# Normalising the source rows on ScalarE instead of VectorE in one stage of a graph network kernel, and moving one addition to the next stage

## The chip, the cores and the metric

One core of a Trainium2 chip runs the whole program. The metric is the device time in microseconds (us) of one execution, as the median of several runs. Engine names are those of the profile: PE is TensorE's matmul row and PEld its weight loads, DVE is VectorE, ACT is ScalarE, POOL is GpSimd, SP is SyncE, which here only issues DMAs.

## The reference, cut to what matters

Four graph layers run one after the other over 100,000 nodes of 96 features, with 25,000 edges sorted by target. Each layer normalises x per row (`_layernorm`) and applies a ReLU. The change touches the third layer:

```python
h = jnp.maximum(_layernorm(x, axis=-1), 0.0)
x = x + _L2_gnn_ref(h, edge_index, edge_attr_4, ...)

def _L2_gnn_ref(x, edge_index, edge_attr, ...):
    def _mlp(h, W, b, gamma, beta):
        h = jax.nn.relu(h @ W + b)
        mu = jnp.mean(h, axis=0)
        var = jnp.mean(jnp.square(h - mu), axis=0)
        return gamma * (h - mu) * jax.lax.rsqrt(var + EPS) + beta
    node_feat = _mlp(x, W_node, b_node, g_node, beta_node)
    edge_feat = _mlp(edge_attr, W_edge, b_edge, g_edge, beta_edge)
    row, col = (edge_index[0], edge_index[1])
    message = jnp.concatenate([x[row], x[col], edge_feat], axis=1)
    message = _mlp(message, W_msg, b_msg, g_msg, beta_msg)
    agg = jax.ops.segment_sum(message, col, num_segments=node_feat.shape[0])
    return agg + node_feat
```

## The kernel before, in words

The edges are cut into 200 tiles of 125 and worked on in 50 groups of 4 tiles (`GT`), 500 edges a group (`GE`). Each stage is a block in which every engine runs its own program: a software pipeline (`pipeline`) that calls `step(at)` once per group, and inside a step works on the group `at` and on groups some steps back (`at.back(k)`). Engines run their own program strictly in the order written; between engines there are counting semaphores. `ready(eng, sem, at)` waits until the group's own count is there, `free(eng, sem, at, ring)` until the group `ring` places earlier has given its buffer back, `landed` for a DMA.

The **message stage** (from L1546) takes the source rows of a group, gathered into `X` by POOL, and the target rows, which already lie in `U` (edge_rows in the profile). In the step of a group, in this order:

- DVE: copies the indices for a later gather, compares targets (`same_target`), adds half a block of node rows (`add_rows`, first half), takes the statistics of the 8 row sets (`stats_both`), counts a group of three steps back (L1751), adds the second half of the node rows, normalises all 8 row sets into `C` (`apply_both`: two subtractions of 125x384 and one product of 125x768), and computes the base of the group two steps back from PSUM (L1763), adds the row of constants (L1765) and the target rows (L1767).
- ACT: turns the group of one step back into `HT` (L1638), scales a node block (L1630, `affine_of`), takes the root for the statistics (L291), then `RT` of two steps back (L1647), `RN` of three steps back (L1652) and last the copy of the sums of three steps back into `U` (L1657).
- PE: first half of a node block's transposes (L1673, `turn_rows`), transposes of `C` into `pT` (L1684), second half of the node block (L1673 again), then for two steps back `pF` (L1693) and `pR` (L1697 to L1699), for three steps back the transposes `pN` (L1706) and the sums `pU` (L1714).
- SP: loads and stores, among them the node block f (L1603), loaded after the wait of L1596 for the second half of `add_rows` of two steps back.

48 node blocks ride along in this stage, one per group. The **carries' stage** (from L1800) then puts together the sums that cross tile borders. There DVE adds the second half of 50 node blocks (L1919) and for each group takes `tot.add` (L958), a product (L1929), four fused products (L1933) and the final addition (L1935), whose result SP stores (L1843), and POOL scatters (L1871). SP's step waits in L1841 for L1935 of two groups back, then stores, and only in its next step issues the next loads.

Of the kernel before, what the change touches and what calls it, by code (L numbers as in the profile page):

```python
# [8 lines left out]
ALU = mybir.AluOpType  # L9
ACT = mybir.ActivationFunctionType  # L10

D = 96
EP = 125
GT = 4
# [97 lines left out]
def ready(eng, sem, at):  # L112

    eng.wait_ge(sem, at.n + 1)
# [19 lines left out]
def build(nc, A, out):  # L134
# [33 lines left out]
    with ctx:  # L168
# [3 lines left out]
        def pb(name, shape, c):  # L172
            return c.enter_context(nc.psum_tensor(name, shape, F32))
# [1340 lines left out]
        def gather_src(pool, X, table, idx, s_staged, s_done, s_gat):  # L1514
# [10 lines left out]
                                                bass.IndirectOffsetOnAxis(ap=idx[at.slot][:, u:u + 1], axis=0)).then_inc(s_gat[at.slot], 16)  # L1525
            pipeline(pool, GR, 0, step)

        def stats_both(v, me, T, at, src_rows):

            one = lambda u: src_rows[:, u, :] if u < GT else U[:, bass.ds(GT * at.n + u - GT, 1), 0:D].rearrange("p a d -> p (a d)")  # L1530
            T.stats(v, me, one, EP, 2 * GT)
# [14 lines left out]
        with ExitStack() as c:  # L1546
# [8 lines left out]
            ROW = [sb(f"l2_row{k}", [EP, GE], I32, c) for k in range(R)]  # L1555
            idx = [sb(f"l2_idx{k}", [EP, GT], I32, c) for k in range(R)]
            norm = [Norm(f"l2{k}", c, EP, 2 * GT) for k in range(2)]
            pT = pb("l2_pt", [D, 2, 512], c)
            pR = pb("l2_pr", [D, 512], c)
            pN = pb("l2_pn", [EP, 512], c)  # L1560
# [22 lines left out]
            with nc.Block() as block:  # L1583
# [32 lines left out]

                @block.gpsimd
                def _(pool):
                    gather_src(pool, X, x2, idx, s_staged, s_c, s_gat)

                @block.scalar
                def _(act):
                    def affine_of(at, i):
                        if len(blocks(at)) > i:
                            b = blocks(at)[i]
                            P, G = shape(b)
                            landed(act, s_ft, b)
                            if not (b.fixed and b.n < 2):
                                act.wait_ge(s_ot, half_done(b, 1) - 4)
                            act.activation(FA[b.pair()][:, 0:G, 0:P], FT[b.slot][:, 0:G, 0:P], ACT.Identity,  # L1630
                                           bias=node_ac[:, 1:2], scale=node_ac[:, 0:1]).then_inc(s_fa, 1)

                    def step(at):
                        o = at.back(1)
                        if is_item(o, GR):
                            ready(act, s_t, o)
                            free(act, s_r, o, 2)
                            act.activation(HT[o.pair()][0:D, :, :], pT[:, :, 0:GE], ACT.Relu).then_inc(s_h, 1)  # L1638
                        affine_of(at, 0)
                        if is_item(at, GR):  # L1640
                            norm[at.pair()].root(act, half_count(at), EP, 2 * GT)
                        o = at.back(2)
                        if is_item(o, GR):
                            ready(act, s_r, o)
                            free(act, s_rs, o, 2)
                            free(act, s_n, o, 2)
                            act.activation(RT[o.pair()][:, :], pR[:, 0:GE], ACT.Relu, bias=msg_bias[:, :]).then_inc(s_rr, 1)  # L1647
                        o = at.back(3)
                        if is_item(o, GR):
                            ready(act, s_n, o)  # L1650
                            free(act, s_u, o, 1)
                            act.activation(RN[:, :, 0:D], by_tile(pN), ACT.Copy).then_inc(s_nc, 1)  # L1652
                        affine_of(at, 1)
                        if is_item(o, GR):
                            ready(act, s_u, o)
                            ready(act, s_b, o)
                            act.activation(U[:, bass.ds(GT * o.n, GT), 0:D + 1], by_tile(pU, D + 1), ACT.Copy).then_inc(s_uc, 1)  # L1657
                    pipeline(act, GR, 3, step)

                @block.tensor  # L1660
                def _(pe):
                    pe.wait_ge(s_one, 3)

                    def turn_rows(at, i, h):
                        if len(blocks(at)) > i:
                            b = blocks(at)[i]
                            P, G = shape(b)
                            g0, n = halves(G)[h]
                            ready(pe, s_fa, b)
                            if h or not (b.fixed and b.n == 0):  # L1670
                                pe.wait_ge(s_o, half_done(b, h) - 1)
                            for g in range(n):
                                last = pe.transpose(pO[0:P, g * D:(g + 1) * D], FA[b.pair()][:, g0 + g, 0:P], ident[0:D, 0:D])  # L1673
                            last.then_inc(s_ot, 1)

                    def step(at):
                        o = at.back(1)
                        turn_rows(o, 0, 0)
                        if is_item(o, GR):
                            ready(pe, s_c, o)  # L1680
                            free(pe, s_h, o, 1)
                            for h in range(2):
                                for u in range(GT):
                                    last = pe.transpose(pT[:, h, u * EP:(u + 1) * EP], C[o.pair()][:, h * GT + u, :], ident[0:EP, 0:EP])  # L1684
                            last.then_inc(s_t, 1)
                        turn_rows(at.back(1), 0, 1)
                        o = at.back(2)
                        if is_item(o, GR):
                            k = o.pair()
                            ready(pe, s_h, o)  # L1690
                            free(pe, s_b, o, 1)
                            for u in range(GT):
                                last = pe.matmul(pF[:, u * D:(u + 1) * D], HT[k][:, 1, u * EP:(u + 1) * EP], Wnode[:, :], start=True, stop=True)  # L1693
                            last.then_inc(s_f, 1)
                            landed(pe, s_efl, o)
                            free(pe, s_rr, o, 1)
                            pe.matmul(pR[:, 0:GE], Wmsg[:, 0, :], HT[k][0:D, 0, :], start=True, stop=False)  # L1697
                            pe.matmul(pR[:, 0:GE], Wmsg[:, 1, :], HT[k][0:D, 1, :], start=False, stop=False)
                            pe.matmul(pR[:, 0:GE], Wc[:, :], EF[o.slot][:, :], start=False, stop=True).then_inc(s_r, 1)  # L1699
                        turn_rows(at.back(1), 1, 0)  # L1700
                        o = at.back(3)
                        if is_item(o, GR):
                            ready(pe, s_rr, o)
                            free(pe, s_nc, o, 1)
                            for u in range(GT):
                                last = pe.transpose(pN[:, u * D:(u + 1) * D], RT[o.pair()][:, u * EP:(u + 1) * EP], ident[0:D, 0:D])  # L1706
                            last.then_inc(s_n, 1)
                        turn_rows(at.back(1), 1, 1)
                        if is_item(o, GR):
                            ready(pe, s_nc, o)  # L1710
                            ready(pe, s_same, o)
                            free(pe, s_uc, o, 1)
                            for u in range(GT):
                                last = pe.matmul(pU[:, u * (D + 1):(u + 1) * (D + 1)], S[o.slot][:, u, :], RN[:, u, :], start=True, stop=True)  # L1714
                            last.then_inc(s_u, 1)
                    pipeline(pe, GR, 3, step)

                @block.vector
                def _(v):
# [18 lines left out]
                    def step(at):  # L1738
# [12 lines left out]
                            v.bn_stats(r_stats[:, bass.ds(o.n, 1), :].rearrange("p a s -> p (a s)"), RT[o.pair()][:, :]).then_inc(s_rs, 1)  # L1751
                        add_rows(at.back(1), 0, 1)
                        if is_item(at, GR):
                            apply_both(v, me, norm[at.pair()], at, X[at.slot], C[at.pair()], s_t, s_c)
                        add_rows(at.back(1), 1, 0)
                        o = at.back(2)
                        if is_item(o, GR):
# [3 lines left out]
                            to = B[o.slot][:, :, :]  # L1761
                            row = lambda j: affine[0:EP, j:j + 1, :].to_broadcast([EP, GT, D])
                            me.done(v.scalar_tensor_tensor(to, by_tile(pF), 0.0, row(0), ALU.max, ALU.mult))  # L1763
                            me.settle()
                            me.done(v.tensor_tensor(to, to, row(1), ALU.add))  # L1765
                            me.settle()
                            v.tensor_tensor(to, to, U[:, bass.ds(GT * o.n, GT), 0:D], ALU.add).then_inc(s_b, 1)  # L1767
                        add_rows(at.back(1), 1, 1)
# [31 lines left out]
        with ExitStack() as c:  # L1800
# [20 lines left out]
            with nc.Block() as block:  # L1821
# [86 lines left out]
                def _(v):  # L1908
# [12 lines left out]
                    def step(at):  # L1921
# [3 lines left out]
                        if is_item(o, GR):  # L1925
# [5 lines left out]
                            landed(v, s_kp, o)  # L1931
                            for u in range(GT):
                                me.done(v.scalar_tensor_tensor(W[k][:, u, :], affine[0:EP, 3, :], T[k][:, u, D:D + 1], W[k][:, u, :], ALU.mult, ALU.add))  # L1933
                            me.settle()
                            v.tensor_tensor(U[:, bass.ds(GT * o.n, GT), 0:D], KP[o.slot][:, :, :], W[k][:, :, :], ALU.add).then_inc(s_x3, 1)  # L1935
                    pipeline(v, GR, 1, step, me)
# [244 lines left out]
```

## Time and profile before

| | before |
|---|---|
| median of 3 runs | 3823.99 us (3817.24 to 3842.75) |
| the profiled execution | 3844.71 us, of which its span is 3843.0 us |
| mean granted TensorE clock | 0.793 of full speed |
| busy share of the span | PE 70%, DVE 73%, ACT 40%, POOL 62% |

All rows of the profile come from the one profiled execution, which is 20.7 us above the median. Busy shares are averages over stages that differ much; the two stages of the change take up some 880 us of the span.

### The profile page before, as it was taken

The numbers are of one execution on the slowest core, as the hardware profiler recorded it, in microseconds if no ns is written. First come the engines' busy times: TensorE is split into PE (matmuls) and PEld (weight loads), VectorE is DVE, ScalarE is ACT, GpSimd is POOL, SyncE is SP. The second block draws the span as 40 slices with busy tenths as digits, with TensorE's granted clock in tenths as the row PEclk, the third lists the DMA queues.
The fourth block names the chain that finished last, engine by engine and source line by source line (L and its number), as shares of the span: only waits on it lengthen the run. The fifth ranks groups of instructions, "written<-read, shape, count | busy, mean of one in ns | idle before, by whom it ended". The sixth has DMA issues, their size and how long they took to land. (4 is left out here: it accounts for less than half of the span.)

```text
span 3843.0 us, 68774 instructions
## 1 busy us (share of the span) xinstructions
PE 2679.5 (70%) x16255; PEld 2067.9 (54%) x16255; DVE 2821.0 (73%) x10751; ACT 1552.5 (40%) x3221; POOL 2373.4 (62%) x1826
## 2 busy tenths in 40 slices
PE   6668888774999688888887677783444278886332
PEld 1256777663666565565654455553333277776221
DVE  8868888874788699999997799883444388885332
ACT  0012222221445588888886344441111066663000
POOL 3587777776888677774322555543556555552787
PEclk9877888876777799999998799995555588886555
DMA  9556666667333477777764677765777532221222
GB/s 320 163 104 129 132 130 132 123 118 67 78 77 71 143 226 219 222 223 211 208 202 142 183 221 225 214 180 162 205 208 207 151 81 73 74 74 36 61 62 46
DMA packets 575757, 566.81 MB, mean 147 GB/s; under 512 B 409420, under 2 KB 465158, under 8 KB 574851
## 3 DMA queue, kind: packets, MB, share of 16 engines
q1 hardware_dynamic: 359425, 393.50, 36.7%
q0 software_dynamic: 185600, 85.32, 13.1%
q10 hardware_dynamic: 30594, 86.60, 6.6%
q14 instruction: 106, 0.87, 0.1%
q8 instruction: 32, 0.52, 0.1%
HBM read 344.66 MB, written 259.93 MB: 157 GB/s over the span
## 5 line engine op out<-in xcount | busy, mean ns | idle before, releaser
L536 POOL DMA_INDIRECT x_table<-l_tot,l_to x200 | 403.8, 2019 | 127.1 <-DMA x_table<-l_tot,l_to 66.8
L1283 POOL DMA_INDIRECT edge_rows<-x_table,dst_i x200 | 242.7, 1214 | 282.3 <-SPq L1255 195.0
L1871 POOL DMA_INDIRECT out_dram<-edge_rows,end_i x200 | 239.1, 1196 | 246.1 <-issue 156.1
L1524 POOL DMA_INDIRECT l_x<-x_table,l_idx x200 | 254.0, 1270 | 218.6 <-issue 188.1
L639 PEld LDWEIGHTS l_plook<-deg_h,l_hot 128*125 128x125 f16 x3200 | 322.0, 154 | 96.9 <-issue 96.6
L639 PE MATMUL l_plook<-deg_h,l_hot 128*125 128x196 f16 x3200 | 331.0, 272 | 45.3 <-DVE l_sq L764 31.1
L1524 POOL DMA_INDIRECT l_x<-out_dram,l_idx x200 | 245.8, 1229 | 181.3 <-issue 173.5
L518 POOL DMA_INDIRECT l_x<-in_x_dram,dst_i x200 | 249.9, 1249 | 141.1 <-DMA l_x<-in_x_dram,dst_i 76.7
L967 POOL DMA_INDIRECT out_dram<-l3b_o,l3b_idx x200 | 241.9, 1210 | 117.6 <-issue 112.7
L1359 PE MATMUL n_pt<-ident,n_c 128*96 128x128 f32 x1566 | 208.9, 277 | 128.2 <-ACT n_c L1337 123.9
L1337 ACT ACTIVATE n_c<-n_x,n_shift,n_rstd 128x96 f32<-128x96 f32 (+1 forms) x783 | 290.1, 458 | 11.5 <-DVEq L1434 11.5
L1032 POOL DMA_INDIRECT l_x<-x_table,l_idx x200 | 250.0, 1250 | 69.2 <-issue 51.3
L1270 POOL DMA_INDIRECT agg_table<-edge_rows,end_i x200 | 238.2, 1191 | 80.8 <-issue 76.8
L951 PE MATMUL l2b_pcar<-l2b_car,l2b_side 2*125 2x97 f32 x400 | 98.3, 422 | 246.9 <-DMA l2b_car<-carry_table 245.7
L1359 PEld LDWEIGHTS n_pt<-ident,n_c 128*96 128x96 f32 x1566 | 170.1, 129 | 154.5 <-ACT n_c L1337 99.7
L651 PE MATMUL l_ptot<-l_msg,l_same 125*125 125x96 f32 x1000 | 162.7, 335 | 121.3 <-ACT l_msg L591 121.3
L1384 PEld LDWEIGHTS n_pz<-WsT,n_h 97*128 97x128 f32 x1566 | 208.2, 194 | 53.5 <-issue 2.7
L951 PEld LDWEIGHTS l2b_pcar<-l2b_car,l2b_side 2*125 2x125 f32 x400 | 87.5, 321 | 260.2 <-DMA l2b_side<-side_table 204.0
L1919 DVE TENSOR_TENSOR n2b_x<-n2b_po,n2b_x 128x384 f32<-128x384 f32 (+1 forms) x100 | 55.1, 556 | 234.1 <-PE n2b_po L1897 231.7
L951 PE MATMUL l3b_pcar<-l3b_car,l3b_side 1*125 1x104 f32 x400 | 99.5, 425 | 178.9 <-DVE l3b_t L958 168.6
L651 PEld LDWEIGHTS l_ptot<-l_msg,l_same 125*125 125x125 f32 x1000 | 153.7, 246 | 129.1 <-ACT l_msg L591 78.8
L1294 ACT ACTIVATE n_h<-n_pt 96x512 f32<-96x512 f32 (+1 forms) x392 | 208.7, 584 | 17.8 <-PE n_pt L1359 17.2
(280 smaller groups left out, 7526.1 us busy)
## 6 DMA issues: line engine op xcount, KB each, us to landing
n_x<-x_table SPq DMA_DIRECT2D x145, 384.0 KB, 3.2
x_table<-in_x_dram SPq DMA_DIRECT2D x16, 2343.8 KB
n_ag<-agg_table SPq DMA_DIRECT2D x97, 384.0 KB
x_table<-n_x SPq DMA_DIRECT2D x97, 384.0 KB
f_table<-n_f ACTq DMA_DIRECT2D x97, 384.0 KB, 3.8
agg_table<-zeros ACTq DMA_DIRECT2D x48, 768.0 KB, 4.7
l_row<-in_dst_dram SPq DMA_DIRECT2D x101, 244.1 KB
n2b_ft<-f_table SPq DMA_DIRECT2D x49, 384.0 KB
```

The costliest lines, as they stand in the source:

```text
L518: pool.indirect_dma_start(X[:, t, :], None, A["x"], bass.IndirectOffsetOnAxis(ap=dst_i[:, t:t + 1], axis=0)).then_inc(s_gat[g % R], 16)
L536: pool.indirect_dma_start(x1, bass.IndirectOffsetOnAxis(ap=to[g % R][:, u:u + 1], axis=0), TOT[g % R][:, u, :], None, compute_op=ALU.add). ...
L639: last = pe.matmul(plook[0:EP, u, k * LH:(k + 1) * LH], H[:, k, j, u * EP:(u + 1) * EP], deg_h[:, s, j, :], start=(j == 0 and s == 0), sto ...
L651: last = pe.matmul(ptot[k][:, i * D:(i + 1) * D], S[k][:, tri(j) + i * EP:tri(j) + (i + 1) * EP], MSG[k][:, j, :], start=(j == i), stop=(j ...
L951: last = pe.matmul(self.pcar[k][:, u * self.w:(u + 1) * self.w], self.side[at.slot][0:self.n, u * EP:(u + 1) * EP], self.car[at.slot][0:se ...
L967: pool.indirect_dma_start(table, bass.IndirectOffsetOnAxis(ap=idx[at.slot][:, u:u + 1], axis=0), rows[at.slot][:, u, :], None, bounds_chec ...
L1032: pool.indirect_dma_start(X[at.slot][:, u, :], None, x1, bass.IndirectOffsetOnAxis(ap=idx[at.slot][:, u:u + 1], axis=0)).then_inc(s_gat[at ...
L1283: pool.indirect_dma_start(U[:, t, 0:D], None, x2, bass.IndirectOffsetOnAxis(ap=dst_i[:, t:t + 1], axis=0)).then_inc(s_xd, 16)
L1337: last = act.activation(C1[T][0:P, g, :], X[o.slot][0:P, g, :], ACT.Relu, bias=shift[T][0:P, g:g + 1], scale=norm[T].rstd[0:P, g:g + 1])
L1359: last = pe.transpose(p[:, g // 4, (g % 4) * P:(g % 4 + 1) * P], C[at.pair()][0:P, g, :], ident[0:P, 0:P])
L1524: pool.indirect_dma_start(X[at.slot][:, u, :], None, table, bass.IndirectOffsetOnAxis(ap=idx[at.slot][:, u:u + 1], axis=0)).then_inc(s_gat ...
L1871: pool.indirect_dma_start(out, bass.IndirectOffsetOnAxis(ap=end_i[:, t:t + 1], axis=0), U[:, t, 0:D], None, bounds_check=top, oob_is_err=F ...
```

## The change

In the message stage, DVE normalises only the four sets of target rows (`apply_half`). It also computes `shift`, minus mean times reciprocal root, for the four sets of source rows, and signals `s_m`. ACT then normalises the source rows in four activations (`src_half`), which stand at the end of ACT's step, and signals `s_ca`. PE's transposes of `C` wait for `s_ca` beside `s_c`; POOL's gather waits for `s_ca` in the place of `s_c`. The addition of the row of constants (L1765) leaves the message stage and is done in the carries' stage.

```diff
+        def apply_half(v, me, T, at, C, shift, s_t, s_m, s_ca, s_c, reciprocal):
+            free(v, s_ca, at, 2)
+            if reciprocal:
+                T.invert(v, me, half_count(at), EP, 2 * GT)
+            else:
+                v.wait_ge(T.root_ready, half_count(at))
+            me.done(v.scalar_tensor_tensor(shift[at.pair()][:, :], T.mean[:, 0:GT], -1.0, T.rstd[:, 0:GT], ALU.mult, ALU.mult))
+            me.settle()
+            v.sem_inc(s_m, 1)
+            free(v, s_t, at, 2)
+            over = lambda what: what[:, GT:2 * GT].rearrange("p (u a) -> p u a", a=1).to_broadcast([EP, GT, D])
+            me.done(v.tensor_tensor(C[:, GT:2 * GT, :], U[:, bass.ds(GT * at.n, GT), 0:D], over(T.mean), ALU.subtract))
+            me.settle()
+            v.tensor_tensor(C[:, GT:2 * GT, :], C[:, GT:2 * GT, :], over(T.rstd), ALU.mult).then_inc(s_c, 1)
+            ready(v, s_c, at)
+
+        def src_half(act, T, at, X, C, shift, s_t, s_m, s_ca):
+            ready(act, s_m, at)
+            free(act, s_t, at, 2)
+            for u in range(GT):
+                last = act.activation(C[:, u, :], X[:, u, :], ACT.Identity, bias=shift[at.pair()][:, u:u + 1], scale=T.rstd[:, u:u + 1])
+            last.then_inc(s_ca, 1)
...
-                    gather_src(pool, X, x2, idx, s_staged, s_c, s_gat)
+                    gather_src(pool, X, x2, idx, s_staged, s_ca, s_gat)
...
                             act.activation(U[:, bass.ds(GT * o.n, GT), 0:D + 1], by_tile(pU, D + 1), ACT.Copy).then_inc(s_uc, 1)
+                        if is_item(at, GR):
+                            src_half(act, norm[at.pair()], at, X[at.slot], C[at.pair()], shift, s_t, s_m, s_ca)
...
                             ready(pe, s_c, o)
+                            ready(pe, s_ca, o)
...
-                            apply_both(v, me, norm[at.pair()], at, X[at.slot], C[at.pair()], s_t, s_c)
+                            apply_half(v, me, norm[at.pair()], at, C[at.pair()], shift, s_t, s_m, s_ca, s_c, True)
...
                             me.done(v.scalar_tensor_tensor(to, by_tile(pF), 0.0, row(0), ALU.max, ALU.mult))
                             me.settle()
-                            me.done(v.tensor_tensor(to, to, row(1), ALU.add))
-                            me.settle()
                             v.tensor_tensor(to, to, U[:, bass.ds(GT * o.n, GT), 0:D], ALU.add).then_inc(s_b, 1)
...
                                 me.done(v.scalar_tensor_tensor(W[k][:, u, :], affine[0:EP, 3, :], T[k][:, u, D:D + 1], W[k][:, u, :], ALU.mult, ALU.add))
                             me.settle()
+                            me.done(v.tensor_tensor(W[k][:, :, :], W[k][:, :, :], affine[0:EP, 1:2, :].to_broadcast([EP, GT, D]), ALU.add))
+                            me.settle()
                             v.tensor_tensor(U[:, bass.ds(GT * o.n, GT), 0:D], KP[o.slot][:, :, :], W[k][:, :, :], ALU.add).then_inc(s_x3, 1)
```

## Rows read from the trace of the kernel before

**Rows 1.** Windows of message and carries' stage: us, busy per engine (instructions), clock, DMA.

```profile
2200.00:2560.00 360.00, 282.59 (x1659) 195.87 (x1659) 322.52 (x982) 157.23 (x236) 198.37 (x158) 0.94 0.76 221
2640.00:3035.00 395.00, 162.96 (x759) 141.81 (x759) 174.10 (x425) 57.97 (x47) 229.60 (x192) 0.50 0.72 205
```

**Rows 2.** One line of each stage: count, ns min/median/max, first and last start.

```profile
L1767 DVE TENSOR_TENSOR l_base<-l_base,edge_rows x50: 557/558/561, 2155.5 to 2590.6; 125x384 f32<-125x384 f32 x50
L1929 DVE TENSOR_TENSOR l2b_w<-l2b_t,affine x50: 557/558/560, 2630.6 to 3035.9; 125x384 f32<-125x384 f32 x50
```

**Rows 3.** Groups by form, 2200 to 2560: count, busy us, mean ns, idle before.

```profile
L1542 DVE TENSOR_TENSOR l_c<-l_c,l_rstd 125x768 f32<-125x768 f32 x39 | 37.4, 958 | 1.3
L1765 DVE TENSOR_TENSOR l_base<-l_base,affine 125x384 f32<-125x384 f32 x40 | 22.3, 558 | 1.4
L1540 DVE TENSOR_TENSOR l_c<-l_x,l_mean 125x384 f32<-125x384 f32 x39 | 21.8, 558 | 2.2
L276 DVE SCALAR_TENSOR_TENSOR l_w<-l_w,l_both 125x8 f32<-125x8 f32 x39 | 6.5, 167 | 1.3
```

**Rows 4.** Waits, 2200 to 2560 (SP's own too): us in total, times, longest.

```profile
ACT n_fa L1630 <- DMA n_ft<-f_table: 62.1, 32, 3.2
PE n_po L1673 <- DVE n_x L1736: 47.5, 39, 2.7
...
SPq L247 <- DVE n_x L1736: 48.0, 35, 5.2
```

**Rows 5.** Timeline of PE and ACT in one group: start, duration, instruction, idle before.

```profile
2358.70 0.55 PE L1673 MATMUL n_po<-ident,n_fa 96*128 96x96 f32 x4 [1.50 <-DVE n_x L1736]
...
2362.48 0.57 PE L1706 MATMUL l_pn<-ident,l_rt 96*125 96x96 f32 x4
2362.68 0.67 ACT L1647 ACTIVATE l_rt<-l_pr,msg_bias 96x500 f32<-96x500 f32 x1 [1.08 <-PE l_pr L1699]
2363.26 0.48 ACT L1652 ACTIVATE l_rn<-l_pn 125x384 f32<-125x384 f32 x1
...
2363.79 1.11 PE L1714 MATMUL l_pu<-l_rn,l_same 125*125 125x97 f32 x8 [0.73 <-ACT l_rn L1652]
2364.74 0.49 PE L1673 MATMUL n_po<-ident,n_fa 96*128 96x96 f32 x4
2365.03 0.50 ACT L1657 ACTIVATE edge_rows<-l_pu 125x388 f32 x1 [1.30 <-PE l_pu L1714]
2365.07 1.02 PE L1684 MATMUL l_pt<-ident,l_c 125*96 125x125 f32 x8
...
2367.20 0.55 PE L1673 MATMUL n_po<-ident,n_fa 96*128 96x96 f32 x4 [1.12 <-DVE n_x L1736]
```

**Rows 6.** Timeline of ACT in the second layer's stage: four activations of one group.

```profile
1006.73 1.53 ACT L1047 ACTIVATE l_c<-l_x,l_shift,l_rstd 125x96 f32<-125x96 f32 x4
```

**Rows 7.** Timeline of PE after two pauses, and one later step.

```profile
2349.68 0.55 PE L1673 MATMUL n_po<-ident,n_fa 96*128 96x96 f32 x4 [2.37 <-DVE n_x L1736]
...
2385.37 0.55 PE L1673 MATMUL n_po<-ident,n_fa 96*128 96x96 f32 x4 [1.80 <-DVE n_x L1736]
...
2390.84 0.57 PE L1706 MATMUL l_pn<-ident,l_rt 96*125 96x96 f32 x4
```

**Rows 8.** Windows behind those two pauses (columns as in the first group).

```profile
2350.50:2353.50 3.00, 3.00 (x13) 1.49 (x13) 2.73 (x12) 1.43 (x2) 2.42 (x2) 1.00 0.58 136
...
2387.00:2390.00 3.00, 3.00 (x5) 0.94 (x4) 2.79 (x8) 1.08 (x2) 2.39 (x3) 0.50 0.68 173
```

**Rows 9.** Carries' stage: SP's wait, 2640 to 3035, and the block store's issue.

```profile
SPq L247 <- DVE edge_rows L1935: 119.9, 47, 5.0
...
L1850 SPq DMA_DIRECT2D out_dram<-n2b_x x50: 521/1972/3786, 2633.2 to 3038.5; - x50
```

More of the change, by code:

```diff
@@ L1557, in build @@
             norm = [Norm(f"l2{k}", c, EP, 2 * GT) for k in range(2)]
+            shift = [sb(f"l2_shift{k}", [EP, GT], c=c) for k in range(2)]
+            s_m, s_ca = sem("l2_scales_ready"), sem("l2_src_normed")
             pT = pb("l2_pt", [D, 2, 512], c)
```

## The prediction

> **What bounds the kernel now.** I began with the windows of the two stages, to see which engine is near its limit where the change is made. In the message stage DVE is busy 322.5 of 360 us, PE 282.6 and ACT 157.2, at a granted clock of 0.94 [rows 1]. So DVE looks like the bound, and ACT looks free. The starts of one line give the pace: 50 groups from 2155.5 to 2590.6, 49 intervals of 8.88 us [rows 2].
>
> The waits say whether that is all. PE stands before the second half of the node block's transposes 39 times, 47.5 us in all, until DVE has added the first half; SP waits 48.0 us for DVE's additions; ACT waits 62.1 us for the node block's load [rows 4]. So DVE sets the pace, by a small margin: PE's slack is 1.2 us a group. The view that decides is therefore the timeline of PE and ACT in one group, where I looked for what must follow what once the source rows are ACT's [rows 5].
>
> **Message stage: what DVE loses.** Removed are one subtraction of 558 ns, the row of constants, 558 ns, and half of the product of 958 ns, of which a product of 125x384 remains, by the nearest row 558 ns. That is 558 + 558 + 400 = 1.52 us a group. Added is `shift`, by the nearest small row 167 ns [rows 3]. DVE's step gets 1.35 us shorter, or 66 us in 49 intervals, if nothing else is late.
>
> **Message stage: what becomes late.** `src_half` is the last thing in ACT's step, behind the copy of the sums (L1657). That copy waits for `pU`, the last thing but the node block in PE's step. PE's next step begins with the transposes of `C`, which now wait for `s_ca`, and everything else of PE's step is queued behind this wait: the second half of the node block, `pF`, `pR`, `pN`, `pU`. So the wait closes a ring: `pU`, copy, `src_half`, transposes of `C`, rest of PE's step, `pU`. Before the change the transposes of `C` waited only for DVE, and at 2365.07 they ran beside the copy.
>
> Its length from the rows of one group [rows 5]: the second half of the node block starts at 2358.70; `pN` at 2362.48, `RT` at 2362.68 and `RN` at 2363.26 follow; `pU` begins at 2363.79, 0.05 us after `RN` ended; the copy starts at 2365.03 and takes 0.50, so ends 6.83 us after the start. `src_half` is four activations of 125x96 with bias and scale from columns; the same shape in the second layer's stage takes 1.53 us for four [rows 6]. With a hand-over of 0.05, as from `RN` to `pU`, the transposes of `C` start at 8.41. They take 1.02, after which the node block's second half can begin again: 9.43 us. Against 8.88 that is 0.55 more, times 49: **+27 us**, with TensorE at its full clock.
>
> DVE does not enter this ring. `add_rows` can run while PE stands still; the root and `shift` are ready well before 6.83, since DVE's step now ends earlier and the root stands ahead of `RT` in ACT's step. The node block's load has the cover that the longer interval gives it; if that is gone, ACT's root comes late, but `RT` waits for `pR` anyway. The two waits that DVE and ACT get on each other's buffers of two groups back (`s_ca`, `s_t`) are then long over. POOL's gather is released by `s_ca` of four groups back, also long over; no DMA is moved, and SP's queue is as before. I cost all of these at nothing.
>
> **The clock.** In the ring PE stands still from the end of the first node half, 2364.74 + 0.49, to 2365.03 + 0.50 + 1.53 + 0.05: a pause of 1.9 us in every group, besides the pause of 0.73 before `pU`, with only 1.4 us of work between them [rows 5]. Before, the long pause stood before the second node half and was 47.5/39 = 1.2 us on the mean [rows 4]. What do such pauses do to the clock? In this stage there are seven of 1.8 us or more; five go with a fall of the granted clock to 0.50 (1.2 GHz), as the one of 1.80 does, and two do not, as the one of 2.37 [rows 7, 8]. Such a fall costs, from the second node half to `pN`, 2390.84 - 2385.37 = 5.47 us where the group above took 3.78 [rows 5, 7]: 1.69 us. Before, part of it vanished in PE's slack; in the ring nothing takes it up. With two thirds of the 46 groups after the start-up: 31 x 1.69 = **+52 us**. The bounds are none (0) and one in each group (+78).
>
> The Trainium skill (Perfetto Trace Analysis, Matmul Optimizations) says that the matmul engine scales its power with its use, and asks for matmuls back to back in batches. The five falls agree with it. By that rule the change, which makes the pause a part of every group, gets the sum with this term; without the term it is rival 1.
>
> **Carries' stage.** The added addition is the 558 ns of [rows 3] plus some 0.03 us between instructions. The interval is (3035.9 - 2630.6)/49 = 8.27 us [rows 2], and SP waits for L1935 in 47 of 47 groups, 119.9 us [rows 9]. This too is a ring: L1935, SP's stores, SP's next loads, carries, node rows, L1935, but two groups long. If it is tight, the addition costs 50 x 0.59 / 2 = 15 us. The other end is nothing: behind the wait, SP's issue of the block store takes 1.97 us in the median where the shortest took 0.52, so SP stands there for the queue, 1.45 us, more than 0.59 [rows 9]. A gain is excluded, since work is added to a ring and none taken away. I take **+3 us**, nearer to the row of the issue.
>
> **Sum.** 27 + 52 + 3 = +82 us. On the profiled execution that makes 3844.7 + 82 = 3927; that execution stands 20.7 above the median, so against the median of the runs shown it is 3824 + 82 = **3906 us**. About 1% (38 us) is what a measurement of this kernel can tell from no change.
>
> **The rivals.**
>
> 1. The ring binds, but the clock falls no oftener than now. For it: two pauses of more than 2 us without a fall. Against it: five with one, and now a pause in every group. It gives 27 + 3 = +30 if there is no fall and some 27 + 8 x 1.69 + 3 = +44 with eight falls, as many as the 360 us had: 3854 to 3868.
> 2. Faster: DVE is the bound, and its 1.35 us are gained. For it: DVE busy 90%. Against it: the order of ACT's step, which puts `src_half` behind the copy. It decides only if the transposes of `C` need not wait for that copy. SP's wait for DVE, 48.0 us in the 360, caps the gain at 48.0 x 435/360 = 58 us; with 3 for the carries the time is 3769. The Trainium skill (Perfetto Trace Analysis, Optimizing Scalar/DVE Operations) says that it may pay to move work to Scalar where DVE is saturated; that rule asks for this rival.
> 3. As 2, but the node block's load takes the place of DVE: ACT already waits 62.1 us for it, and its load is issued after DVE's addition of two groups back, so a shorter DVE step is worth half in that ring. That is -33 + 3: 3794.
> 4. The clock stays low for long stretches, as in the start-up. At 1.2 GHz throughout, PE's part of the ring, 9.43 less the pauses of 0.73 and 1.9, would double: +6.8 us a group. Half of the groups, 24, makes +163 in the place of the +52: 3824 + 27 + 163 + 3 = 4017. Against it: in all falls of this stage PE came back.
>
> **How the numbers follow.** Forecast 0.64; rival 1 0.20; rivals 2 and 3 together 0.10; rival 4 0.06. The range leaves out rivals 2 to 4: its low end is rival 1 without a fall and with no cost in the carries, 3850; its high end one fall in every group and the tight ring in the carries, 27 + 78 + 15 = +120, or 3944, and a little for groups with two falls: 3950. Slower by over 1%: the forecast, rival 4 and about half of rival 1, 0.80. Within 1%: the rest of rival 1 and a little of rival 3, 0.12. Faster by over 1%: 0.08.
>
> **What would show it.** The interval of L1767's line is 9.4 us or more, where before it was 8.88. PE's waits before the transposes of `C` are ended by ACT's new line, some 1.9 us each, and the wait of the second node half for DVE is all but gone. The granted clock of the stage is clearly under 0.94. DVE's busy share in it falls below 80%. The carries' interval stays under 8.4. The prediction is wrong if PE's transposes still wait for DVE, or if the four activations end before the copy of the sums; wrong in the clock term if the interval is near 9.4 with the clock as before; wrong in the carries if that interval grows by 0.3 or more.

## The result, and the profile after

| | before | after |
|---|---|---|
| median of 4 runs each | 3831.40 us | 4047.04 us (4046.06 to 4067.53) |
| the profiled execution (its span) | 3844.71 us (3843.0) | 4047.68 us (4045.8) |
| mean granted TensorE clock | 0.793 | 0.752 |

The ratio is 1.0571, with a 95% interval from 1.0532 to 1.0611: 5.7% slower. The forecast had the sign, but the time lies 97 us above the upper end of its range.

First the paces. One line of each stage, with count, duration in ns (min/median/max), first and last start, answers to [rows 2]:

```profile
L1794 DVE TENSOR_TENSOR l_base<-l_base,edge_rows x50: 557/558/559, 2138.6 to 2782.1; 125x384 f32<-125x384 f32 x50
L1956 DVE TENSOR_TENSOR l2b_w<-l2b_t,affine x50: 557/558/601, 2827.6 to 3238.5; 125x384 f32<-125x384 f32 x50
```

The message stage's 49 intervals last 643.5 us, 13.13 each, where they lasted 435.1, or 8.88: +208.4 us. The carries' take 410.9 in the place of 405.3: 8.39 each, +5.6. The way from the last start in one stage to the first in the next grew from 40.0 to 45.5, and the stages ahead took 16.9 less in this execution. With 0.2 behind, that is the 202.8 us between the spans. So nearly all of the loss lies in the message stage.

The windows answer to [rows 1] in the first two lines (us, busy per engine with instructions, granted clock, DMA share, GB/s); then come stretches cut where the clock changes:

```profile
2200.00:2560.00 360.00, 292.48 (x1138) 198.99 (x1137) 193.34 (x653) 143.29 (x270) 134.93 (x108) 0.64 0.52 153
2850.00:3240.00 390.00, 156.12 (x727) 135.87 (x727) 196.90 (x466) 55.50 (x45) 224.53 (x188) 0.50 0.73 203
...
2401.70:2425.30 23.60, 21.35 (x68) 14.55 (x69) 12.51 (x42) 7.78 (x14) 9.05 (x8) 0.50 0.57 165
...
2452.80:2456.20 3.40, 1.98 (x17) 1.63 (x15) 0.83 (x2) 1.94 (x5) 2.79 (x3) 1.00 0.58 154
2456.20:2466.40 10.20, 9.07 (x27) 5.81 (x28) 6.20 (x23) 3.35 (x6) 1.94 (x3) 0.50 0.47 149
2466.40:2469.80 3.40, 2.00 (x17) 1.65 (x15) 0.87 (x2) 1.94 (x5) 2.79 (x3) 1.00 0.56 156
2469.80:2480.10 10.30, 9.17 (x28) 5.91 (x28) 6.15 (x23) 3.35 (x6) 2.12 (x3) 0.50 0.48 142
```

DVE's 322.5 us of work in the 360 have become 193.3, and DMA's share fell from 0.76 to 0.52: neither is near a limit. PE shows more busy time than before, 292.5 against 282.6, with fewer matmuls, 1138 against 1659. A mean clock of 0.64 between the two levels means 72% of the stage at 1.2 GHz. Once settled, the clock repeats with the group: 3.4 us at 2.4 GHz, in which PE works for 2.0, then 10.2 at 1.2 GHz, in which it works for 9.1. Elsewhere it stays low for 23.6 us.

The timeline shows what lies in each part. PE, then ACT, with start, duration, instruction and the idle time before it; this answers to [rows 5]:

```profile
2454.07 1.11 PE L1743 MATMUL l_pu<-l_rn,l_same 125*125 125x97 f32 x8 [0.73 <-ACT l_rn L1678]
2455.01 0.50 PE L1701 MATMUL n_po<-ident,n_fa 96*128 96x96 f32 x4
2457.33 1.87 PE L1713 MATMUL l_pt<-ident,l_c 125*96 125x125 f32 x8 [1.82 <-issue]
2459.00 0.84 PE L1701 MATMUL n_po<-ident,n_fa 96*128 96x96 f32 x4
2459.64 1.88 PE L1722 MATMUL l_pf<-Wnode,l_ht 97*125 97x96 f32 x8
2461.32 1.88 PE L1726 MATMUL l_pr<-l_ht,Wmsg 96*96 96x500 f32 x2
...
2464.65 1.87 PE L1728 MATMUL l_pr<-l_ef,Wc 96*96 96x500 f32 x2
2466.32 0.63 PE L1735 MATMUL l_pn<-ident,l_rt 96*125 96x96 f32 x4
2467.67 1.11 PE L1743 MATMUL l_pu<-l_rn,l_same 125*125 125x97 f32 x8 [0.71 <-ACT l_rn L1678]
...
2455.32 0.50 ACT L1683 ACTIVATE edge_rows<-l_pu 125x388 f32 x1 [1.30 <-PE l_pu L1743]
2455.71 1.53 ACT L1549 ACTIVATE l_c<-l_x,l_shift,l_rstd 125x96 f32<-125x96 f32 x4
...
2466.56 0.67 ACT L1673 ACTIVATE l_rt<-l_pr,msg_bias 96x500 f32<-96x500 f32 x1 [5.00 <-PE l_pr L1728]
2467.14 0.47 ACT L1678 ACTIVATE l_rn<-l_pn 125x384 f32<-125x384 f32 x1
```

The ring stands as drawn: `pU`, the copy (L1683), the four activations (L1549), the transposes of `C` (L1713), the rest of PE's step, `pU`. PE stands 1.82 us ahead of the transposes. Behind that pause the transposes, `pF` and `pR` run at 1.2 GHz: a pair of `pR` takes 1.88 where it took 1.00 at the full clock. The clock is back just as PE comes to `pN`, and so the high level falls on the part in which PE is short of work.

The waits answer to [rows 4 and 9] (us in total, times, longest; the message stage, then SP's in the carries' stage from 2850 to 3240):

```profile
ACT l_rt L1673 <- PE l_pr L1728: 123.1, 27, 5.1
DVE l_same L327 <- PE l_pu L1743: 106.9, 27, 5.4
...
PE l_pt L1713 <- issue: 47.9, 27, 1.8
...
SPq L247 <- DVE edge_rows L1964: 136.8, 46, 5.0
```

PE's wait for DVE ahead of the second node half, 47.5 us in 39 waits before, is gone. In its place stands one of 47.9/27 = 1.77 us ahead of the transposes. The profile calls it "issue" and names no releaser, but in the timeline it ends 0.09 us after the four activations do (2455.71 + 1.53 = 2457.24, against 2457.33). DVE and ACT now wait for PE.

### The profile page after: what moved, and what is told of

Its sections match the earlier page's. It is cut to its first block and busy times, and to the rows that moved or that the text cites. A ratio compares the mean times of both kernels' runs of the same rounds, so it can differ in the third digit from the quotient of the medians.

```text
span 4045.8 us, 69113 instructions
## 1 busy us (share of the span) xinstructions
PE 2852.4 (71%) x16255; PEld 2179.1 (54%) x16255; DVE 2790.8 (69%) x10751; ACT 1618.6 (40%) x3421; POOL 2370.4 (59%) x1826
## 5 line engine op out<-in xcount | busy, mean ns | idle before, releaser
L651 PE MATMUL l_ptot<-l_msg,l_same 125*125 125x96 f32 x1000 | 152.6, 320 | 122.1 <-ACT l_msg L591 121.9
L1384 PEld LDWEIGHTS n_pz<-WsT,n_h 97*128 97x128 f32 x1566 | 208.4, 194 | 53.5 <-issue 2.7
L651 PEld LDWEIGHTS l_ptot<-l_msg,l_same 125*125 125x125 f32 x1000 | 143.5, 231 | 130.8 <-ACT l_msg L591 86.5
L1910 ACT ACTIVATE n2b_fa<-n2b_ft,node_ac 96x1024 f32<-96x1024 f32 (+1 forms) x50 | 61.7, 1234 | 360.2 <-DMA n2b_ft<-f_table 355.5
```

The lines of the kernel that those rows point to most:

```text
L651: last = pe.matmul(ptot[k][:, i * D:(i + 1) * D], S[k][:, tri(j) + i * EP:tri(j) + (i + 1) * EP], MSG[k][:, j, :], start=(j == i), stop=(j ...
```

## The experiments

The theory: the order in ACT's step closes the ring, and its regular pause keeps the clock low for most of each group, which is where most of the 208 us went. The rivals: the four activations and the new waits cost the time themselves, wherever they stand; or the moved addition costs it; or the ring is simply that long at the full clock. A second question was why DVE's saving bought nothing even with the order mended. Where one time is given without an interval, it is of one run.

**The four activations ahead of the copy** (e1_src_ahead_of_copy):

```diff
                             act.activation(RN[:, :, 0:D], by_tile(pN), ACT.Copy).then_inc(s_nc, 1)
+                        if is_item(at, GR):
+                            src_half(act, norm[at.pair()], at, X[at.slot], C[at.pair()], shift, s_t, s_m, s_ca)
                         affine_of(at, 1)
                         if is_item(o, GR):
...
                             act.activation(U[:, bass.ds(GT * o.n, GT), 0:D + 1], by_tile(pU, D + 1), ACT.Copy).then_inc(s_uc, 1)
-                        if is_item(at, GR):
-                            src_half(act, norm[at.pair()], at, X[at.slot], C[at.pair()], shift, s_t, s_m, s_ca)
```

> The change, with the four activations of the source rows moved in ACT's step from behind the copy of the sums to ahead of it (behind RN). Theory A, the ring: the activations no longer wait for pU, so from the second node half to the next one it is RN's end at 5.05, 1.53 for the activations, 0.05 and 1.02 for the transposes of C, 7.65 us at full clock; DVE's step or the node block's load sets the pace again, 8.0 to 8.8 us, the clock is 0.9 or more, and the time is 3790 to 3835. Theory B, the work itself is dear on ACT wherever it stands: the interval stays above 10 us and the time above 3900.

Measured: 3828.83 us, ratio to before 0.9994 (0.9969 to 1.0020). The whole loss is gone, with the same instructions on the same engines. The interval is (2570.0 - 2127.9)/49 = 9.02 us and the clock 0.90. PE and ACT in one group of it:

```profile
2399.66 0.49 PE L1701 MATMUL n_po<-ident,n_fa 96*128 96x96 f32 x4
2400.19 1.03 PE L1713 MATMUL l_pt<-ident,l_c 125*96 125x125 f32 x8
...
2407.87 1.03 PE L1713 MATMUL l_pt<-ident,l_c 125*96 125x125 f32 x8
...
2398.55 1.53 ACT L1549 ACTIVATE l_c<-l_x,l_shift,l_rstd 125x96 f32<-125x96 f32 x4
2399.99 0.48 ACT L1685 ACTIVATE edge_rows<-l_pu 125x388 f32 x1
```

The activations end at 2400.08, while PE still works on the node half, and the transposes follow at 2400.19 without a pause; this group takes 7.68 us. So it is the place of the activations that costs, not the activations or the waits that come with them. But the mean of 9.02 shows no gain, so something else holds most groups; that is taken up below.

**The two halves of the change alone.** In e2_constants_alone the kernel before gets only the moved addition, out of the message stage and into the carries'; in e4_activations_alone the kernel after gets it moved back:

```diff
-                            me.done(v.tensor_tensor(to, to, row(1), ALU.add))
-                            me.settle()
...
+                            me.settle()
+                            me.done(v.tensor_tensor(W[k][:, :, :], W[k][:, :, :], affine[0:EP, 1:2, :].to_broadcast([EP, GT, D]), ALU.add))
```

(for e4 with the signs turned round)

> The kernel before with one part of the change alone: the row of constants is added in the carries' stage. Theory A: the carries' interval grows by 0.12 as in the changed kernel (+6 us), the message stage gains between nothing and 0.59 us a group (0 to -29): 3805 to 3838. Theory C, the moved addition brings a good part of the loss: 3900 or more.

> The change without the moved addition: the row of constants stays in the message stage, the source rows are ACT's. Theory A: DVE isn't in the ring, so the message stage's interval stays at 13.1 us, the carries' interval goes back to 8.27, and the time is 4036 to 4047. Theory C, the moved addition matters: under 4000.

Measured: the addition alone 3829.95 us, ratio 0.9991 (0.9971 to 1.0012), with 8.33 us an interval in the carries' stage; the activations alone 4040.92 us, ratio 1.0550 (1.0513 to 1.0587), with 13.20 us a message interval at a clock of 0.63. The addition costs nothing that can be told, and the half of the change with the activations carries the whole loss; by e1 it is their place that does. In the profile of e2 the message interval is 9.09 us at a clock of 0.84, so the shorter step of DVE brought no shorter stage there either.

**The pause filled with work.** In e3_pause_filled and e7_pause_part_filled the order stays as in the change, but PE transposes the identity into a spare bank ahead of its wait, 12 or 4 times a group (the 12 of the diff is 4 in the second):

```diff
                         turn_rows(o, 0, 0)
                         if is_item(o, GR):
+                            for j in range(12):
+                                pe.transpose(pD[:, (j % 4) * NP:(j % 4 + 1) * NP], ident[:, :], ident[:, :])
                             ready(pe, s_c, o)
                             ready(pe, s_ca, o)
```

> The change, with twelve transposes of the identity (128x128, into a PSUM bank that nobody reads) ahead of PE's wait for the source rows, 1.55 us of work at full clock in a pause of 1.9. Theory A, ring times clock: the ring keeps its length and the clock stays up, so the interval is 9.4 to 9.7 us at a clock of 0.95 or more, and the time is 3855 to 3880. Rival, the long interval comes from waits and not from the clock: the interval stays at 13 us or grows, 4047 or more.

> As e3, with four transposes in the place of twelve: about 0.5 of the 1.9 us pause is filled, 1.4 are left, as long as pauses after which the clock fell in 3 of 12 cases in the kernel before. If the clock goes by the length of the pause: some groups fall, the interval lies between 9.4 and 11 us, 3860 to 3930. If any pause in every group keeps it low: 12 us or more, 3990 or more.

Measured: with 12 transposes 3835.67 us, ratio 1.0013 (0.9990 to 1.0035); with 4, 3857.39 us. Both lie below what was expected, and with 4 no group fell, which neither reading had. Window, line and timeline of the kernel with 12:

```profile
2200.00:2560.00 360.00, 310.09 (x2116) 236.24 (x2114) 279.29 (x940) 206.33 (x391) 188.13 (x151) 1.00 0.75 214
```

```profile
L1797 DVE TENSOR_TENSOR l_base<-l_base,edge_rows x50: 557/558/559, 2134.1 to 2574.6; 125x384 f32<-125x384 f32 x50
```

```profile
2401.53 1.03 PE L1716 MATMUL l_pt<-ident,l_c 125*96 125x125 f32 x8 [0.51 <-issue]
2402.40 0.49 PE L1702 MATMUL n_po<-ident,n_fa 96*128 96x96 f32 x4
...
2408.84 1.47 PE L1710 MATMUL l_pd<-ident 128*128 128x128 f32 x12
2410.83 1.03 PE L1716 MATMUL l_pt<-ident,l_c 125*96 125x125 f32 x8 [0.52 <-issue]
```

The same of the kernel with 4:

```profile
2200.00:2560.00 360.00, 276.10 (x1799) 202.50 (x1799) 279.89 (x947) 205.19 (x389) 188.50 (x152) 1.00 0.74 214
```

```profile
L1797 DVE TENSOR_TENSOR l_base<-l_base,edge_rows x50: 557/558/559, 2134.8 to 2586.3; 125x384 f32<-125x384 f32 x50
```

```profile
2402.07 1.03 PE L1716 MATMUL l_pt<-ident,l_c 125*96 125x125 f32 x8 [1.38 <-issue]
...
2406.66 0.57 PE L1738 MATMUL l_pn<-ident,l_rt 96*125 96x96 f32 x4
```

Here PE does more work in every group, work that nobody uses, and the stage is 192 to 203 us shorter: 451.5 and 440.5 us against 643.5. The ring is still there, 9.30 us from one transposes of `C` to the next in the group shown, 9.19 on the mean of the 37 settled groups from 2208.46 to 2548.67, and so is the waiting for ACT; only the clock is different, 1.00 in both windows. That settles it: of the 13.13 us, 8.99 to 9.21 are the stage's interval with the ring at the full clock, and the rest is the clock. The kernel with 4 still pauses 1.38 us in each group, and there the clock holds until 2557.6, for all but the last 2.4 of the 360 us.

**Less filling**: 2 transposes (e10_two_transposes) or one (e11_one_transpose), the same edit with another count.

> As e7, with two transposes in the place of four, so that the regular pause is about 1.65 us. If the clock goes by the length of the pause with an edge between 1.4 (e7, no fall) and 1.9 (the changed kernel, low for three quarters of the time): between 3860 (no fall) and 4040 (low), and the time tells on which side of the edge 1.65 lies.

> As e10 with one transpose, a pause of about 1.8 us. On the same reading it is at least as slow as e10; if the edge lies above 1.8, 3860, else 3950 to 4047.

Measured: 3986.26 and 3987.19 us. The windows of the kernel with 2:

```profile
2200.00:2560.00 360.00, 297.82 (x1284) 209.79 (x1282) 205.42 (x697) 154.86 (x292) 147.04 (x119) 0.69 0.57 164
...
2399.70:2423.50 23.80, 21.88 (x70) 14.88 (x71) 12.44 (x43) 7.88 (x14) 9.09 (x9) 0.50 0.58 166
2423.70:2437.10 13.40, 9.00 (x63) 6.71 (x61) 8.65 (x31) 8.10 (x17) 5.43 (x5) 1.00 0.53 154
```

Two transposes of `C` in the timeline of the kernel with 2:

```profile
2428.20 1.03 PE L1716 MATMUL l_pt<-ident,l_c 125*96 125x125 f32 x8 [1.60 <-issue]
2437.36 1.87 PE L1716 MATMUL l_pt<-ident,l_c 125*96 125x125 f32 x8 [1.60 <-issue]
```

The window of the kernel with 1:

```profile
2200.00:2560.00 360.00, 292.54 (x1267) 206.04 (x1266) 206.43 (x699) 155.84 (x294) 148.71 (x120) 0.70 0.58 165
```

The two can't be told apart (0.9 us), so between one transpose and two nothing is decided. With two, the same pause of 1.60 us goes once with the full clock (2428.20) and once with a fall (2437.36), so its length alone does not decide which group falls; pause and added work change together in these runs and are not told apart. From none to one, 60 us come back; from two to four, 129 us. The time goes with the clock in all of them: 0.64, 0.70, 0.69, 1.00, 1.00 for 0, 1, 2, 4 and 12 transposes, at intervals of 13.13, 12.08, 12.11, 9.21 and 8.99 us.

**Where DVE's saving went.** To take the clock out of the comparison, 6 transposes of the identity stand behind the transposes of `C`, in the mended order (e5_ahead_of_copy_and_filled) and in the kernel before (e6_before_and_filled):

```diff
                             last.then_inc(s_t, 1)
+                            for j in range(6):
+                                pe.transpose(pD[:, (j % 4) * NP:(j % 4 + 1) * NP], ident[:, :], ident[:, :])
                         turn_rows(at.back(1), 0, 1)
```

> As e1, the activations ahead of the copy of the sums, and with six transposes of the identity (0.8 us at full clock) behind the transposes of C, where PE waits for DVE. It asks where DVE's saving went in e1, whose interval was 9.02 us at a clock of 0.90. If the clock took it: clock 0.97 or more, the interval PE's own 7.65 + 0.8 = 8.4 to 8.5, 3805 to 3815. If the loads set the pace as well: clock 0.97 or more and the interval still 8.8 or more, 3825 to 3840.

> The kernel before with the same six transposes behind the transposes of C. If the eight falls of the clock cost the kernel before something: the interval falls from 8.88 to 8.7 or less, 3815 to 3827. If PE's slack took them up: within 0.3% of the kernel before.

Measured: 3825.42 us, ratio 0.9982 (0.9959 to 1.0004), and 3826.95 us, ratio 0.9989 (0.9970 to 1.0007). Both run at a clock of 0.99 or more and both at 8.74 us an interval. DVE is busy 279.9 us of the 360 in the one, 328.1 in the other: by that its step is 1.17 us shorter (by the durations of its instructions 1.35, but they overlap), and the pace is the same to the hundredth. The waits in the message stage, of e5 and then of e6:

```profile
ACT n_fa L1657 <- DMA n_ft<-f_table: 60.8, 36, 2.4
...
DVE l_same L327 <- DMA l_row<-in_dst_dram: 47.7, 35, 2.2
```

```profile
ACT n_fa L1631 <- DMA n_ft<-f_table: 83.9, 37, 3.3
...
DVE l_same L327 <- DMA l_row<-in_dst_dram: 6.8, 16, 1.2
```

DVE now stands for the load of the target numbers (`ROW`), 47.7 us in the place of 6.8: 1.0 us a group more, which takes up most of the 1.17. ACT stands for the node block's load in both. Three runs asked what about the loads it is. In e8_filled_without_target_loads the kernel of e5 loads `ROW` only for the first four groups; in e9_filled_and_targets_on_act_queue ACT issues that load, two groups ahead, and not SP; e12_before_with_targets_on_act_queue does the same to the kernel before.

```diff
-                            free(sp, s_same, at, R)
-                            sp_seen(sp)
-                            sp.dma_start(ROW[at.slot][:, :], edge_row(A["dst"], at.n)).then_inc(s_row[at.slot], 16)
+                            if at.fixed and at.n < R:
+                                sp.dma_start(ROW[at.slot][:, :], edge_row(A["dst"], at.n)).then_inc(s_row[at.slot], 16)
```

This is the edit of e8, in SP's step. In e9 and e12 the three lines go out, and in ACT's step, behind the root, stands

```diff
+                        load_row(at.back(-AHEAD))
```

> As e5, but the rows of targets (244 KB a group) are loaded for the first four groups alone and used again by all later ones, so the sums are taken over the wrong edges; it leaves out 46 loads. If SP's queue and the loads set the pace in e5: the interval gets 0.3 us or more shorter, 15 us or more off the time of e5. If they don't: the interval as in e5.

> As e5 (activations ahead of the copy, six transposes), with the loads of the target rows issued by ACT, two groups ahead, instead of SP. e8 without these loads went at 7.95 us a group, e5 at 8.74. If it was SP's queue, in which each load stands behind the others: the interval comes to 8.0 to 8.3 and the time to 3788 to 3810. If it was the DMA engines' work: the bytes are the same, the interval stays at 8.6 to 8.8, 3818 to 3830. A loss, if ACT is held up while it issues: 9 us or more, over 3840.

> The kernel before with the loads of the target rows issued by ACT alone. If DVE sets its pace, as its 90% busy suggests: within 0.5% of before, 3815 to 3845. If SP's queue does as well: 3800 to 3815.

Measured: without the loads 3786.42 us at 7.95 us an interval, 0.79 less than e5. On ACT's queue 3836.40 us, ratio 0.9997 (0.9981 to 1.0014), 8.83 us an interval at a clock of 0.95, between the reading of the DMA engines' work and that of a loss; the kernel before with it 3857.27 us, ratio 1.0061 (1.0038 to 1.0083), a small loss that neither reading had. The waits for the node block's load and SP's for DVE, first without the target loads:

```profile
ACT n_fa L1656 <- DMA n_ft<-f_table: 19.7, 28, 1.6
...
SPq L247 <- DVE n_x L1767: 161.3, 38, 5.9
```

and with them on ACT's queue:

```profile
ACT n_fa L1654 <- DMA n_ft<-f_table: 86.7, 37, 4.7
...
SPq L247 <- DVE n_x L1773: 74.4, 38, 5.1
```

So the loads of the stage set the pace once DVE is relieved. Only taking the target loads out helps: then SP has time to stand still and ACT waits a third as long. (SP's wait for DVE's comparison goes with them; it shows in no wait of e5.) A different queue takes DVE's wait away, leaves the node block's load late and gains nothing, which speaks against SP's order of issue, though the clock was a little lower than in e5. Whether it is bytes, descriptors or their landing is not settled: the DMA share is 0.75 in e5 and 0.79 in e9, and neither is full. No kernel here that does all of the work is faster than before by more than can be told; the best, e5, is at 0.9982 with 1 inside its interval.

## Why the prediction was right in sign and wrong in size

**What bounds the kernel.** "DVE sets the pace, by a small margin" was about right: the margin is so small that 1.17 us less of DVE gave nothing (e5 against e6). The prediction gave PE's slack of 1.2 us as that margin. The nearer limit, by e5 and e8, was the loads, which it had only as rival 3, with half of the gain left; in the mended order none was left.

**What becomes late.** Right. The ring, its members and the 1.9 us of pause came as written: 1.82 in the timeline, 1.77 on the mean. Its length at the full clock was forecast as 9.43 and is 9.30 in the group of e3 shown, 9.19 on the mean; the forecast let the second node half wait for the transposes' 1.02 us, and it starts 2402.40 - 2401.53 = 0.87 behind them. Over the stage this term is (9.21 - 8.88) x 49 = +16 us by e7 or (8.99 - 8.88) x 49 = +5 by e3, against the +27.

**The clock: the step that failed.** "With two thirds of the 46 groups after the start-up: 31 x 1.69 = +52 us", and its bound of +78, were mis-sized. By the same two runs the term is (13.13 - 9.21) x 49 = +192, or (13.13 - 8.99) x 49 = +203 us. Both factors were too small. Falls: the clock is low in nearly every group, for 72% of the stage. Price: in one group PE takes from the transposes of `C` to `pN` 2466.32 - 2457.33 = 8.99 us, where the kernel of e7 takes 4.59 at the full clock (2402.07 to 2406.66), so 4.40 and not 1.69; 46 groups at 4.40 make 202 us. The 1.69 came from a fall that lasted 3.4 us and gave back the clock in the middle of `pR`; that the next fall would last as long was never asked. The kernel before spoke against it: two of its eight falls were longer (columns as in [rows 1]):

```profile
2212.60:2219.40 6.80, 5.77 (x17) 3.57 (x18) 6.44 (x22) 1.50 (x2) 5.00 (x4) 0.50 0.64 180
2431.10:2448.10 17.00, 16.42 (x51) 10.70 (x51) 13.36 (x40) 5.41 (x8) 8.33 (x7) 0.50 0.69 206
```

Besides, 1.69 was read from the second node half on, while in the ring the transposes of `C` stand behind the pause too. In the kernel after the low level stays through all of the transposes, `pF` and `pR`, in some groups on into the next. The bound of one fall in each group moved only the count and left the price fixed, so it was no bound.

The Trainium skill (Perfetto Trace Analysis, Matmul Optimizations) says that the matmul engine scales its power with its use, and asks for matmuls back to back. The runs agree with it: work without use in the pause brings 13.13 us down to 9.21.

**Rival 4** was the nearest, 4017 us at a chance of 0.06: long stretches at 1.2 GHz, which it gave to half of the groups. "In all falls of this stage PE came back" was held against it; that was true of a kernel without such a pause in every group, and even there it once took 17.0 us. **Rival 1** is ruled out by the clock of 0.64, but with the pause filled and the clock up the time is near it: 3857 us in e7, within its 3854 to 3868, and 3836 in e3, below it. **Rival 2** is the mended order: there the transposes don't wait for the copy, the condition that the prediction set for it. Its gain of 58 us did not come (e1 0.9994, e5 0.9982). The Trainium skill (Perfetto Trace Analysis, Optimizing Scalar/DVE Operations) says that moving work to Scalar may make sense where DVE is saturated. In this case the relieved DVE waits for a load, 47.7 us in the 360, so the measurement decides against a gain here.

**The carries' stage.** Forecast +3, measured +5.6 us (8.39 for 8.27) in the changed kernel; by itself the addition can't be told from nothing (e2). SP's wait for L1964 grew from 119.9 to 136.8 us.

**The signs that were named** came, all of them: an interval above 9.4, PE's pauses of some 1.9 us ahead of the transposes of `C` (ended by ACT as far as the times tell, since the profile names no releaser), the node half's wait for DVE gone, the clock under 0.94, DVE's share at 54%, the carries' interval at 8.39. But two of them were open at the far end, and so they could not have told +52 us from +192.

## What to carry to other kernels

Before work moves to an idle engine, look at what stands ahead of it in that engine's program: behind an instruction that waits for the consumer, it closes a ring; here the same four activations ahead of that instruction cost nothing that could be told. Price a pause that TensorE will make in every round by a bound in which all work between two pauses runs at 1.2 GHz, not by the falls of a kernel in which pauses were rare; a few useless transposes in the pause tell cheaply which part of a loss is the clock. And before relieving the busiest engine, see how far behind it the loads are: 90% busy was worth nothing here.

## What the runs showed of the hardware that was not expected

- A small difference in the pause, and in the work before it, decided much: with pauses of 1.38 us the granted clock stayed up for 357.6 of 360 us (e7), with 1.60 us at the full clock it was 0.69 on the mean (e10), and with 1.77 us it was low for 72% of the time.
- A low level can outlast unbroken work. In the settled groups PE works 9.1 of 10.2 us at 1.2 GHz, and from 2457.33 to 2466.32 it stands still not once; in the kernel before, the level was back after 3.4 us of such work in one place, between 2386.7 and 2390.1, and after 17.0 us in another, between 2431.1 and 2448.1. Why the one takes so much longer is open; no run here tells.
- In the settled pattern the clock is back when PE has least to do, 2.0 us of work in 3.4.
